# Products that nobody reads, put into three waits of TensorE ahead of the experts

## The chip, the core and the metric

The kernel runs on one core of a Trainium2 chip. The metric is the device time of one launch in microseconds (us). TensorE (PE) multiplies, VectorE (DVE) and ScalarE (ACT) work on tiles, GpSimd (POOL) issues gather and scatter DMAs, SyncE (SP) issues the other DMAs. The profile gives TensorE's granted clock as a share of full speed: 1.00 is 2.4 GHz and 0.50 is 1.2 GHz.

## What is computed

One transformer layer on 8 sequences of 512 tokens with 256 channels: a layer norm, a global latent attention and a local attention (window 64), each with a residual, a layer norm of their sum added to the input, and then a mixture of 8 experts of which each token uses two.

```python
x = x + _layernorm(_L0_attn_ref(_layernorm(x), ...))
...
gate_logits = xs @ gate_w
topw, sel = jax.lax.top_k(gate_logits, K)
...
for i in range(E):
    h = jax.nn.silu(xs @ w1[i]) * (xs @ w3[i])
    out = out + comb[:, i:i + 1] * (h @ w2[i])
```

The second residual adds the layer norm of the experts' sum.

## The kernel before

The program has two blocks, one after the other. In each, every engine has its own instruction list, and the lists meet only through semaphores. Between the blocks all engines meet once: each finishes its list, says so, and GpSimd releases them together (line 296).

The first block, `attend`, walks through 16 items (8 sequences, each with a global and a local attention). An item is cut into steps, and what an engine does at each step is laid down in tables (`places`, `tail_flow`): two score chunks, the products of earlier probabilities with the values (`pv_unit`), projections of later items, and the tail of a sequence whose two attentions are done. That tail is a chain over the engines for each batch `b`: normalise, write the rows for the experts into `Ff` (DVE, line 1112), turn them over on TensorE (`turn_f`, line 758, eight 128x128 transposes), copy them out of PSUM (ACT line 954, DVE line 1121), multiply by the gate (`logits`, line 768, sixteen small products), pick the two best experts (DVE, lines 1126 to 1144), count the places in each expert's region (`ranks`, lines 779 and 781, fourteen small products), work out the slots (DVE `tail_6`, lines 1147 to 1176), and scatter the rows to `xs` in DRAM (POOL, line 612, eight indirect DMAs for a batch). When the last batch's slots are known, DVE makes the table of tiles (`tile_table`, lines 253 to 291), SP and ACT fill the ends of the regions with padding (lines 561 and 962), and SP reads from the table which expert's weights are wanted first (line 567).

TensorE's own list ends with the tails of batches 6 and 7. It does `project_out` (line 724) for the last item, `turn_f(6)`, `logits(6)`, `ranks(6)`, then `turn_f(7)`, `logits(7)`, `ranks(7)`, and reaches the meeting point.

The second block, `experts`, takes tiles of 256 rows. For tile 0 SP loads the rows (`load_x`, line 1336), TensorE turns them over (`turn_x`, line 1401, four transposes into the PSUM tile `XB`), ACT and DVE split them into a high and a low part (`hx` line 1479, `lx` line 1565), and in the same way split the weights (ACT line 1465, DVE line 1551). Then TensorE runs 8 steps a tile: `first` (line 1418, twelve products of 256 columns) and, three steps later, `second` (line 1428, six such products). From there TensorE's list is dense to the end of the experts.

`SC` is the pair of PSUM tiles that hold scores, and `exped` counts the score chunks that ACT has read. `ones_b` is a 128x128 bf16 tile of ones, `ident` the 128x128 f32 identity.

Of the kernel before, what the change touches and what calls it, by code (L numbers as in the profile page):

```python
# [24 lines left out]
P = 128  # L25
B, S, D = 8, 512, 256
# [40 lines left out]
NK = len(ITEMS)  # L67
# [10 lines left out]
CHUNK0 = [sum(KVH * CPG[l] for l, _ in ITEMS[:k]) for k in range(NK + 1)]  # L78


def steps(k):
    return KVH * CPG[ITEMS[max(k, 0)][0] if k < NK else 1]


def after(k, s, kts):


    out = []
    for i in (k - 1, k):
        if 0 <= i < NK:  # L90
            l, past = ITEMS[i][0], s + (steps(i) if i < k else 0)
            for g in range(KVH):
                for kt in kts:
                    last = CPG[l] * g + LAST[l][kt]
                    if last + 2 - last % 2 == past:
                        out.append((i, g, kt))
    return out
# [12 lines left out]
def places(k):  # L110
    return WIDE if steps(k) == 20 else NARROW if k <= 12 else ENDING if k < NK else LAST_OUT


def parts_at(name, k, s):

    return [i for i, at in enumerate(places(k)[name]) if at == s and 0 <= k + 1 < NK]
# [100 lines left out]
def spread(ap, dims):  # L217

    return bass.AP(ap.tensor, ap.offset, [list(ap.ap[0])] + dims)
# [74 lines left out]
def attend(nc, A, dram):  # L294

    with ExitStack() as ctx:
        def sb(name, shape, dt=F32):
            return ctx.enter_context(nc.sbuf_tensor(name, shape, dt))

        def pb(name, shape, dt=F32):  # L300
            return ctx.enter_context(nc.psum_tensor(name, shape, dt))

        def sem(name):
            return ctx.enter_context(nc.semaphore(name))
# [4 lines left out]
        def K(name, rows=P):  # L309
            at, n = CONST[name]  # L310
            return const[0:rows, at:at + n]

        ident = K("ident")

        before_b = sb("before_b", [P, P], BF16)
        ones_b = sb("ones_b", [P, P], BF16)
# [56 lines left out]
        SC = [pb(f"SC{n}", [P, 1024]) for n in range(2)]  # L373
# [27 lines left out]
        scored, exped, pv_done = sem("scored"), sem("exped"), sem("pv_done")  # L401
# [24 lines left out]
        def open_bank(pe, key):  # L426

            n, at = BANK[key]
            if at > 0:
                pe.wait_ge(pr_freed[n], at)  # L430
            return PR[n]

        def done(ins, key):
            ins.then_inc(pr_full[BANK[key][0]], 1)
# [185 lines left out]
        def _(pe):  # L620
            mm, tr = nc.tensor.matmul, nc.tensor.transpose
# [106 lines left out]
            def turn(k, f):  # L728
                l, b = ITEMS[k]
                key = ("turn", k, f)  # L730
                if l == 0:
                    pe.wait_ge(h_ready, b + 1)
                else:
                    for u in two:
                        pe.wait_ge(*freed(("wo", ITEM[(0, b)], u)))
                pr = open_bank(pe, key)
                for t in range(TT):
                    last = tr(pr[:, t * P:(t + 1) * P], Hs[:, b % HRING, t, f * P:(f + 1) * P], ident)
                done(last, key)
# [32 lines left out]
            def ranks(b):  # L772
                key = ("ranks", b)
                pe.wait_ge(picks_ready, b + 1)
                pr = open_bank(pe, key)
                for t in range(TT + 1):
                    out = pr[:, t * E:(t + 1) * E]
                    for s in range(min(t, TT)):
                        last = mm(out, ones_b[:, :], ohb[:, s, :], start=(s == 0), stop=(t == TT and s == TT - 1))
                    if t < TT:  # L780
                        last = mm(out, before_b[:, :], ohb[:, t, :], start=(t == 0), stop=True)
                done(last, key)

            def half(k):
                at = places(k)
                for s in range(steps(k)):
                    units = after(k, s, range(TT))
                    if s == 0 and 0 < k < NK and ITEMS[k][0] > ITEMS[k - 1][0]:
                        pv_unit(*units.pop(0))
                    if 0 <= k < NK and s % 2 == 0:  # L790
                        score_chunk(k, s)
                        score_chunk(k, s + 1)
                    for i, g, kt in units:
                        pv_unit(i, g, kt)
                    if k + 2 < NK and s == at["turn"]:
                        for f in range(DH):
                            turn(k + 2, f)
                    for i in parts_at("parts", k, s):
                        parts(k + 1, PARTS[i])
                    if 0 <= k - 1 < NK and s in at["out"]:  # L800
                        project_out(k - 1, at["out"].index(s))
                    if k + 2 < NK and s in at["project"]:
                        project(k + 2, at["project"].index(s))
                    for f in range(DH):
                        for b in tails_at(f"f_turn{f}", k, s):
                            turn_f(b, f)
                    for b in tails_at("logits", k, s):
                        logits(b)
                    for b in tails_at("ranks", k, s):
                        ranks(b)  # L810

            for k in HALVES:
                half(k)
# [405 lines left out]
def experts(nc, A, dram):  # L1219


    with ExitStack() as ctx:
# [15 lines left out]
        ident = K("ident")  # L1238
# [24 lines left out]
        XB = pb("XB", [P, DH * MT])  # L1263
# [127 lines left out]
        @block.tensor  # L1391
        def _(pe):
            mm = nc.tensor.matmul

            def turn_x(j, r, s):
                pe.wait_ge(x_in[s], 16 * (r + 1))
                if not (isinstance(j, int) and j == 0):
                    pe.wait_ge(x_lo, j)
                for m in range(MT // P):
                    for a in range(DH):  # L1400
                        last = nc.tensor.transpose(XB[:, a * MT + m * P:a * MT + (m + 1) * P],  # L1401
                                                   xg[:, s, m, a * P:(a + 1) * P], ident)
                last.then_inc(x_psum, 1)

            def first(j, s, f):

                n, k, c = FC * j + f, f % RING, slice(f * P, (f + 1) * P)
                if f % 2 == 0:
                    pe.wait_ge(w_lo, NQ * j + f // 2 + 1)
                if f == 0:  # L1410
                    pe.wait_ge(x_lo, j + 1)
                if not (isinstance(n, int) and n < RING):
                    pe.wait_ge(gated, n - RING + 1)
                for i, (hi, lo) in enumerate(((hi1, lo1), (hi3, lo3))):
                    out = HB[k][:, i * MT:(i + 1) * MT]
                    for a in range(DH):
                        for p, (w, x) in enumerate(((hi, hx), (hi, lx), (lo, hx))):
                            last = mm(out, w[:, a, c], x[:, s, a, :], start=(a == 0 and p == 0),  # L1418
                                      stop=(a == DH - 1 and p == 2))
                last.then_inc(h_psum, 1)  # L1420

            def second(j, s, f):

                n, k = FC * j + f, f % RING
                pe.wait_ge(h_lo, n + 1)
                for m in range(MT // P):
                    for p, (h, w) in enumerate(((hh, hi2), (hh, lo2), (lh, hi2))):
                        last = mm(YB[s][:, m, :], h[:, k, m * P:(m + 1) * P], w[:, f, :],  # L1428
                                  start=(f == 0 and m == 0 and p == 0),
                                  stop=(f == FC - 1 and m == MT // P - 1 and p == 2))  # L1430
                last.then_inc(l2_done, 1)

            turn_x(0, 0, 0)

            def tile(j, r, s):
                for f in range(FC):
                    first(j, s, f)
                    if f >= LP:
                        if f == LP and not (isinstance(r, int) and r == 0):
                            pe.wait_ge(y_read, j - UNROLL + 1)  # L1440
                        second(j, s, f - LP)
                    elif not (isinstance(j, int) and j == 0):
                        second(j - 1, (s - 1) % UNROLL, FC - LP + f)
                    if f == 4:
                        nxt = (s + 1) % UNROLL
                        turn_x(j + 1, r if nxt else r + 1, nxt)

            j, _ = tiles(pe, tile)
            for f in range(FC - LP, FC):
                second(j, UNROLL - 1, f)  # L1450
# [281 lines left out]
```

## Time and profile before

| | us |
|---|---|
| three runs: lowest, median, highest | 1314.71, 1315.55, 1316.81 |
| the profiled execution, its own time | 1315.16 |
| its span, first to last instruction | 1311.9 |
| TensorE busy | 1141.6 |
| VectorE busy | 861.0 |
| ScalarE busy | 603.7 |

The mean granted clock is 0.943. The profiled execution's own time is 3.3 us above its span, for the launch around it. A busy time is a sum over the whole span, with waits of very different kinds between, so it doesn't say what bounds a stretch; that is read from the stretch. In a row of the timeline the number in brackets is how long the engine had sat idle ahead of the row's first instruction, and the name behind the arrow is what ended it.

### The profile page before, as it was taken

How to read it: one execution, taken by the hardware profiler on the slowest of the kernel's cores; microseconds unless marked ns; L12 is line 12 of the kernel's file. 1: busy time of each engine (PE TensorE's matmuls, PEld its weight loads, DVE VectorE, ACT ScalarE, POOL GpSimd, SP SyncE). 2: the span in 40 equal slices, each digit the busy share in tenths (PEclk: the TensorE clock that was granted, in tenths of full speed). 3: DMA queues.
4: the chain of work that ended last, by engine and by line, in shares of the span. 5: the costliest groups of instructions: out<-in, count | busy, mean ns of one | idle time of the engine just before them, and what ended most of it. 6: DMA issues, size and time to landing. Idle time of an engine off the chain costs nothing.

```text
span 1311.9 us, 29904 instructions
## 1 busy us (share of the span) xinstructions
PE 1141.6 (87%) x9450; PEld 964.3 (74%) x9450; DVE 861.0 (66%) x2475; ACT 603.7 (46%) x1196; POOL 245.0 (19%) x218
## 2 busy tenths in 40 slices
PE   4699999898989898664499999999999999999961
PEld 3455566565656565543499999999999999999961
DVE  6465567676767767655566766757575767657556
ACT  5477776666666755441222423333232424233216
POOL 4111111122131311233111121112111111112110
PEclk8799999899999998996699999999999999999995
DMA  8687668788786868835714215151414233141144
GB/s 272 167 199 182 155 165 199 160 196 205 173 214 147 218 149 199 233 116 171 252 27 107 49 32 128 32 128 30 122 25 103 56 81 80 32 128 28 31 131 152
DMA packets 106190, 173.03 MB, mean 132 GB/s; under 512 B 9968, under 2 KB 74224, under 8 KB 102000
## 3 DMA queue, kind: packets, MB, share of 16 engines
q1 hardware_dynamic: 90416, 148.66, 43.1%
q0 software_dynamic: 13440, 17.97, 8.0%
q10 hardware_dynamic: 2240, 5.26, 1.0%
q8 instruction: 46, 0.75, 0.3%
q14 instruction: 48, 0.39, 0.1%
HBM read 112.69 MB, written 59.16 MB: 131 GB/s over the span
## 4 chain that ended last, share of the span: by engine, by line
PE 40%; DVE 6%; issue 3%; ACT 1%; DVEq 1%; DMA 0%; ACTq 0%; SPq 0%
PE HB L1418 26%; PE YB L1428 13%; DVE lo L1551 2%; PE XB L1401 1%; DVE prod L1596 1%; DVE hh L1598 1%; DVE lh L1600 1%; ACT hi L1465 1%; DVE got L1615 1%; DVE cst L1623 1%; ACT got L1523 0%; DVEq L1302 0%; DMA xg<-xs 0%; DVE cmv L1627 0%; DVE lx L1565 0%
## 5 line engine op out<-in xcount | busy, mean ns | idle before, releaser
L1418 PE MATMUL HB<-hx,hi 128*128 128x256 f32 x1152 | 326.3, 283 | 1.5 <-DVE lx L1565 1.5
L1418 PE MATMUL HB<-lx,hi 128*128 128x256 f32 x1152 | 322.6, 280 | 0.0
L1418 PE MATMUL HB<-hx,lo 128*128 128x256 f32 x1152 | 322.6, 280 | 0.0
L850 ACT ACTIVATE probs<-SC 128x1024 f32<-128x1024 f32 (+2 forms) x288 | 252.0, 904 | 145.1 <-PE SC L636 87.5
L1504 ACT ACTIVATE gate_s<-HB 128x256 f32<-128x256 f32 x288 | 107.9, 382 | 346.7 <-PE HB L1418 336.5
L1596 DVE TENSOR_TENSOR prod<-gate_s,HB 128x256 f32<-128x256 f32 x288 | 120.8, 420 | 155.5 <-ACT gate_s L1504 109.9
L1418 PEld LDWEIGHTS HB<-hx,hi 128*128 128x128 f32 x1152 | 219.2, 190 | 1.9 <-DVE lo L1551 1.9
L1418 PEld LDWEIGHTS HB<-lx,hi 128*128 128x128 f32 x1152 | 217.7, 189 | 0.0
L1418 PEld LDWEIGHTS HB<-hx,lo 128*128 128x128 f32 x1152 | 217.5, 189 | 0.0
L1380 POOL DMA_INDIRECT ys<-ysb,dest_u x72 | 114.9, 1595 | 542.7 <-ACT ysb L1488 516.1
L1428 PE MATMUL YB<-hi,hh 128*128 128x256 f32 x576 | 163.2, 283 | 13.8 <-issue 10.3
L1428 PE MATMUL YB<-hi,lh 128*128 128x256 f32 x576 | 160.9, 279 | 0.0
L1428 PE MATMUL YB<-lo,hh 128*128 128x256 f32 x576 | 160.7, 279 | 0.0
L636 PE MATMUL SC<-QS,KS 128*128 128x256 f32 x608 | 122.3, 320 | 40.6 <-ACT probs L850 19.7
L636 PEld LDWEIGHTS SC<-QS,KS 128*128 128x128 f32 x608 | 97.4, 201 | 70.6 <-issue 37.8
L703 PE MATMUL OP<-probs,VA 128*32 128x192 f32 (+4 forms) x2048 | 139.8, 392 | 0.0
L1600 DVE TENSOR_TENSOR lh<-prod,hh 128x256 fp32r<-128x256 f32 x288 | 122.5, 425 | 9.8
L1428 PEld LDWEIGHTS YB<-hi,hh 128*128 128x128 f32 x576 | 109.4, 190 | 16.8 <-issue 10.5
L601 POOL TENSOR_TENSOR R<-R,T 128x320 f32<-128x320 f32 x64 | 55.4, 865 | 355.2 <-DVE T L1042 355.2
L1070 DVE STREAM_TRANSPOSE turned<-OP 128x512 f32<-128x512 f32 x64 | 45.7, 713 | 109.2 <-PE OP L703 109.2
L1428 PEld LDWEIGHTS YB<-lo,hh 128*128 128x128 f32 x576 | 109.6, 190 | 0.0
L1428 PEld LDWEIGHTS YB<-hi,lh 128*128 128x128 f32 x576 | 109.0, 189 | 0.0
(162 smaller groups left out, 1623.3 us busy)
## 6 DMA issues: line engine op xcount, KB each, us to landing
QS<-q_stack SPq DMA_DIRECT2D x64, 512.0 KB, 10.4
KS<-k_stack SPq DMA_DIRECT2D x64, 384.0 KB, 8.7
raw<-in_w SPq DMA_DIRECT2D x96, 256.0 KB, 3.4
q_stack<-hl_q SPq DMA_DIRECT2D x64, 256.0 KB
xg<-xs SPq DMA_DIRECT2D x38, 260.0 KB, 2.8
k_stack<-hl_k SPq DMA_DIRECT2D x32, 256.0 KB
ys<-pads SPq DMA_DIRECT2D x1, 4352.0 KB, 18.0
Hs<-in_x SPq DMA_DIRECT2D x8, 512.0 KB, 9.8
```

What stands on the lines that cost most here:

```text
L601: nc.gpsimd.tensor_tensor(R[:, t, :], R[:, t, :], T2[:, t % 2, :], ALU.add).then_inc(rot_ready, 1)
L636: return mm(spread(out[:, at:at + 1], [[stride, HPG], [1, 64]]), KS[:, g, version, kt * P:(kt + 1) * P], spread(q, [[S, HPG], [1, 64]]), s ...
L703: last = mm(OP[32 * h:32 * h + 32, kt * P:kt * P + w], VA[k % VRING][:, kt, g, :], weights(k, g, kt, h), start=(kt == 0 and l == 0), stop= ...
L850: return nc.scalar.activation(spread(probs[:, 0, at:at + 1], dst), spread(SC[c % 2][:, 512 * bank:512 * bank + 1], src), ACT.Exp, scale=SCALE)
L1070: v.transpose(turned[:, :], OP[:, :]).then_inc(op_read, 1)
L1380: nc.gpsimd.indirect_dma_start(dram["ys"], bass.IndirectOffsetOnAxis(ap=dest_u[:, s, m:m + 1], axis=0), ys[:, s, m, :], None, compute_op=A ...
L1418: last = mm(out, w[:, a, c], x[:, s, a, :], start=(a == 0 and p == 0), stop=(a == DH - 1 and p == 2))
L1428: last = mm(YB[s][:, m, :], h[:, k, m * P:(m + 1) * P], w[:, f, :], start=(f == 0 and m == 0 and p == 0), stop=(f == FC - 1 and m == MT // ...
L1504: nc.scalar.activation(gate_s[:, k, :], HB[k][:, 0:MT], ACT.Silu).then_inc(silu_done, 1)
L1551: last = v.tensor_tensor(lo, raw, hi.bitcast(F32), ALU.subtract)
L1596: v.tensor_tensor(prod[:, k, :], gate_s[:, k, :], HB[k][:, MT:2 * MT], ALU.mult).then_inc(gated, 1)
L1600: v.tensor_tensor(lh[:, k, :], prod[:, k, :], hh[:, k, :].bitcast(F32), ALU.subtract).then_inc(h_lo, 1)
```

## The change

A function `keep_warm(n)` is added to TensorE's list in the first block. It waits until ACT has read the last scores, then issues n bf16 products of the ones tile with a row of 512 ones into the first score tile, which nobody reads any more. It is called with 28 behind `ranks(6)` and with 60 behind `ranks(7)`. In the second block sixteen f32 products of the identity with itself go into the first 128 columns of `XB` ahead of `turn_x` of tile 0, which writes over them. No other engine's list changes, and no instruction of TensorE is moved or taken out.

```diff
+            def keep_warm(n):
+
+                pe.wait_ge(exped, CHUNK0[NK])
+                for _ in range(n):
+                    mm(SC[0][:, 0:512], ones_b[:, :], spread(ones_b[:, 0:1], [[0, 512]]), start=True, stop=True)
+
             def half(k):
...
                     for b in tails_at("ranks", k, s):
                         ranks(b)
+                        if b >= B - 2:
+                            keep_warm(28 if b == B - 2 else 60)
...
+            for _ in range(16):
+                mm(XB[:, 0:P], ident, ident, start=True, stop=True)
             turn_x(0, 0, 0)
```

TensorE's list around the first addition, as a difference against the kernel before (L758 is `turn_f(7)`, L768 `logits(7)`, and L788 the new product):

```order
 L781 MATMUL PR<-ohb,before_b 128x8
 L779 MATMUL PR<-ohb,ones_b 128x8 x4
+L788 MATMUL SC<-ones_b 128x512 x28
 L758 MATMUL PR<-const,Ff 128x128 x8
 L768 MATMUL PR<-gate,FT 128x8 x8
```

The 28 products now stand between `ranks(6)` and `turn_f(7)`. The same list of the changed kernel, from the end of `ranks(7)` to the first products of the experts (the branches are the way into the second block, whose line numbers stand eight or ten higher than before):

```order
L781 MATMUL PR<-ohb,before_b 128x8
L779 MATMUL PR<-ohb,ones_b 128x8 x4
L788 MATMUL SC<-ones_b 128x512 x60
L296 UNCONDITIONAL_BRANCH
L1399 UNCONDITIONAL_BRANCH
L1442 MATMUL XB<-const 128x128 x16
L1409 MATMUL XB<-const,xg 128x128 x4
L1426 MATMUL HB<-hx,hi 128x256
```

The 60 products stand ahead of the meeting point, and the 16 behind it, ahead of `turn_x`.

## Rows read from the trace of the kernel before

**Rows 1.** Windows: stretch, its length, busy us of each engine, granted clock, DMA

```profile
585.99:590.14 4.15, 0.04 (x4) 0.00 (x0) 3.98 (x14) 0.50 (x2) 3.23 (x4) 1.00 0.78 226
590.14:593.55 3.41, 3.38 (x8) 2.75 (x9) 1.39 (x4) 0.00 (x0) 0.66 (x1) 0.50 0.95 264
593.55:600.38 6.83, 4.79 (x33) 4.21 (x32) 4.47 (x24) 2.98 (x7) 0.00 (x0) 1.00 1.08 368
600.38:642.73 42.35, 7.72 (x57) 6.71 (x57) 23.55 (x108) 8.07 (x17) 15.36 (x16) 0.50 0.47 154
642.73:648.16 5.43, 5.43 (x25) 5.43 (x26) 3.40 (x9) 1.07 (x3) 0.00 (x0) 0.50 1.00 390
648.16:654.00 5.84, 5.84 (x54) 5.84 (x52) 4.80 (x12) 2.99 (x7) 0.00 (x0) 1.00 0.72 286
```

**Rows 2.** Timeline of TensorE, 590 to 643 us: start, length, what

```profile
590.17 5.37 PE L724 MATMUL PR<-WO,OT 128*128 128x256 f32 x16 [4.14 <-DVE OT L1082]
595.38 1.04 PE L758 MATMUL PR<-const,Ff 128*128 128x128 f32 x8
597.20 1.92 PE L768 MATMUL PR<-gate,FT 128*128 128x8 f32 x16 [0.79 <-ACT FT L954]
...
601.62 0.25 PE L779 MATMUL PR<-ohb,ones_b 128*128 128x8 bf16 x4
610.09 1.97 PE L758 MATMUL PR<-const,Ff 128*128 128x128 f32 x8 [8.22 <-DVE Ff L1112]
612.89 3.56 PE L768 MATMUL PR<-gate,FT 128*128 128x8 f32 x16 [0.83 <-issue]
...
618.95 0.25 PE L779 MATMUL PR<-ohb,ones_b 128*128 128x8 bf16 x4
640.11 1.12 PE L1401 MATMUL XB<-const,xg 128*128 128x128 f32 x4 [20.91 <-DMA xg<-xs]
```

**Rows 3.** Instructions of line 296, the meeting of the engines: ns, start

```profile
L296 POOLq DRAIN  x1: 15342/15342/15342, 620.8 to 620.8; - x1
...
L296 SPq DRAIN  x1: 13/13/13, 633.9 to 633.9; - x1
...
L296 PEldq EVENT_SEMAPHORE  x1: 51/51/51, 636.3 to 636.3; - x1
```

**Rows 4.** Timeline of GpSimd: last scatter of batch 6, first and last of batch 7

```profile
617.85 0.96 POOL L612 DMA_INDIRECT xs<-Ff,slot_u  x1 [0.30 <-issue]
...
621.03 0.96 POOL L612 DMA_INDIRECT xs<-Ff,slot_u  x1 [2.23 <-DVE slot_u L1176]
...
629.88 0.96 POOL L612 DMA_INDIRECT xs<-Ff,slot_u  x1 [0.30 <-issue]
```

**Rows 5.** Timeline of the other engines from the meeting to tile 0

```profile
636.41 3.23 ACT L1465 ACTIVATE hi<-raw 128x512 fp32r<-128x512 f32 x6 [16.91 <-PEq L296]
637.27 1.62 SPq L1336 DMA_DIRECT2D xg<-xs  x2
638.11 3.70 DVE L1551 TENSOR_TENSOR lo<-raw,hi 128x512 fp32r<-128x512 f32 x6 [8.55 <-ACT hi L1465]
...
641.26 0.60 ACT L1479 ACTIVATE hx<-XB 128x512 fp32r<-128x512 f32 x1 [1.62 <-PE XB L1401]
...
641.89 0.69 DVE L1565 TENSOR_TENSOR lx<-XB,hx 128x512 fp32r<-128x512 f32 x1
```

**Rows 6.** The chain that ended last, start of the experts: start, us, what

```profile
642.73 8.23 PE HB L1418 x48
...
653.77 0.44 PE XB L1401 x4
654.21 1.39 PE HB L1418 x12
```

**Rows 7.** Windows as in the first group, behind the last product of the experts

```profile
1283.21:1286.45 3.24, 0.00 (x0) 0.00 (x0) 0.36 (x2) 2.99 (x8) 1.48 (x1) 1.00 0.00 0
1286.45:1290.00 3.55, 0.00 (x0) 0.00 (x0) 3.06 (x12) 3.52 (x10) 1.63 (x2) 0.50 0.66 70
```

## The prediction

> **What bounds the kernel here.** I read the windows with their granted clock first. The experts run without a gap at a clock of 1.00 (2.4 GHz) from 648.16 us on, but the whole stretch ahead of them, from 600.38 to 648.16, shows 0.50 (1.2 GHz), and in its first 42.35 us TensorE is busy for 7.72 only [rows 1]. So I ask which of TensorE's work in that stretch lies on the path, and what it would take at 1.00.
>
> The timeline of TensorE shows the three waits [rows 2]: 8.22 us between `ranks(6)`, which ends at 601.87, and `turn_f(7)` at 610.09; 20.91 us between `ranks(7)`, which ends at 619.20, and `turn_x` at 640.11; the meeting of the engines lies in this second one, so the 60 fall ahead of it and the 16 behind it. The same work stands there at both clocks: eight transposes take 1.04 us at 595.38 and 1.97 at 610.09, sixteen gate products 1.92 at 597.20 and 3.56 at 612.89.
>
> The meeting is released at 636.3 [rows 3]. SP was there at 633.9, TensorE since 619; last is POOL, whose drain runs from 620.8 for 15.34 us, to 636.2. POOL's list is the eight scatters of batch 7 from 621.03, which waited 2.23 us for the slots [rows 4], so `logits(7)` is on the path to the meeting. Behind it two chains meet at `lx`, 641.89: the load of the rows, `turn_x` and `hx`, ending at 641.86, and the split of the first weights by ACT and DVE, ending at 641.81 [rows 5]. The first product of the experts follows at 642.73, 6.43 after the release, and from there TensorE sets the time [rows 1, 6].
>
> How the clock moved is read from the same windows. It rose 3.4 us after `project_out` began (590.17 to 593.55) and 5.4 us after the experts began (642.73 to 648.16) [rows 1, 2]. It fell 4.15 us after TensorE had gone idle at 585.99 and 3.24 after it had at 1283.21, and 4.8 us after the end of `project_out` at 595.54, although transposes and gate products ran in that time [rows 1, 2, 7]. I use a rise after 3.4 to 5.4 us of dense work, 4.4 in the middle, and a fall 3.2 to 4.8 us after its end.
>
> **The change part by part.** The price of a product of 512 columns isn't in the trace for this shape. Products of 256 columns take 5.43/25 = 0.217 us each at half clock and 1.39/12 = 0.116 at full [rows 1, 6]; twice that is 0.43 and 0.23.
>
> *The 28.* They start at 601.87, at half clock. With a rise after 4.4 us, 10.2 of them have run; the other 17.8 take 4.1 us, and the end is 610.4. With 3.4 and 5.4 it is 609.9 and 610.8. `turn_f(7)` could start at 610.09, so they delay it by 0.3 us (0 to 0.7).
>
> *What it gives.* `turn_f(7)` at full clock saves 1.97 - 1.04 = 0.93 us, `logits(7)` 3.56 - 1.92 = 1.64 if the clock holds. With the 0.83 us of copies between them [rows 2], logits then run from 612.3 to 614.2, up to 3.8 us after the last of the 28; with a fall after 3.2 us the last part runs at half clock and costs 0.6. So the slots come earlier by 0.93 + 1.64 - 0.3 = 2.3 us, at worst by 1.3. POOL can't use all of it: the last scatter of batch 6 lets the next start at 617.85 + 0.96 + 0.30 = 619.11, which is 1.92 before 621.03 [rows 4]. SP's way to the meeting hangs on the same slots through the table of tiles and has 2.4 us of slack [rows 3]. I take 1.7 us, between 1.3 and 1.92 and nearer to the cap, and so a release at about 634.5.
>
> *The 60.* They start about 617 (619.20 - 2.3). With a rise after 4.4 us they take 4.4 + 49.8 x 0.23 = 15.9 us and end at 632.8, with 5.4 at 633.2, and with the clock still up 13.8 us, at 630.7. All lie ahead of the release, which they therefore don't move; nobody waits for them but the meeting. Cost: 0, the cover being POOL's scatters and drain.
>
> *The 16.* The nearest rows are transposes of the same 128x128 f32 shape: 1.97/8 = 0.25 us at half clock, 1.04/8 = 0.13 at full [rows 2]. That makes 2.1 us at full clock and 3.9 at half, beside the 3.8 us from the release to `turn_x` (636.3 to 640.11), in which the row load lands. Cost: 0 to 0.1.
>
> *`turn_x`.* Four transposes take 0.44 us at full clock and 1.12 at half [rows 2, 6]. Next late is the weight split, which ends 0.05 us ahead of `hx`: the gain is 0.05.
>
> *The start of the experts.* The first 48 products took 8.23 us and would take 48 x 0.116 = 5.6 at full clock, so 2.6 us are at stake if ACT and DVE keep up. But between the last of the 16 and the first product of the experts lies a new gap. If the 16 run at full clock, they end 2.1 us after the release, and the first product comes at 6.4: 4.3 us with nothing but four transposes. Of the three falls above (3.2, 4.15, 4.8) two are shorter. So I expect that the clock has dropped again when the experts start, and that they pay for a rise once more, 4.4 us in the middle against 5.43 here. Half of the difference is 0.5; I count 0.3 of it, as the executions of the kernel before will not all have had the long one. The ends are 0 and 2.6.
>
> A rule of the Trainium skill bears on that gap. "TensorE: Matmul & The Clock Gate", Part 4, says of transposes that the full clock "doesn't engage for transpose-mode (it doesn't count as PE-busy the same way)". By it the four transposes don't break the gap, the clock drops and the time is the forecast below; if they counted as work, there would be two gaps of about 2 us in place of one, the clock would hold, and the time would be that of the first rival. The rows agree in so far as the clock fell 4.8 us after `project_out` in spite of eight transposes, but the gate products stand there too, so no row shows the transposes alone.
>
> **The sum.** -1.7 (release) - 0.05 - 0.3 = -2.05 us. The profiled execution took 1315.16, so 1313.1; it lies 0.4 under the median of the runs, 1315.55, from which the same sum gives 1313.5. I say 1313.3.
>
> **The rivals.**
> *The clock holds to the experts.* For it: it held for 4.8 us once, and if the clock has dropped before the 16, they run at half clock, end about 3.9 us after the release and lift it just before the experts, 2.5 us ahead, which is less than every fall seen. Against it: two of three falls are shorter than the gap of 4.3. Then 1.9 + 0.05 + 2.6 = 4.5 us go: 1310.6 from the profiled execution, 1311.0 from the median, 1310.8.
>
> *The gain is gone before it is used.* The rise comes as the 28 end and the clock drops before the gate products, so that 0.93 less 0.7 of delay is left, or POOL's drain, of whose 15.3 us the last 5.3 follow the end of the last scatter [rows 3, 4], doesn't move with the scatters; and the experts start at half clock as before. Then about 1315.3.
>
> *Slower: products of ones don't raise the clock.* It decides at the meeting, which TensorE reaches last if the rise takes over 8 us (13.8 + 0.465 times the rise is then more than the 17.5 us there are). If it never comes, the 28 take 28 x 0.43 = 12.0 us and end at 613.9, 3.8 late; `ranks(7)` ends at 623.0, and the 60 take 25.8 and end at 648.8, 12.5 us after the old release. The result is 1327.7. Against it: every dense stretch of products in the rows raised the clock within 5.4 us. For it: the rows hold no product of this shape and no constant data.
>
> **How the numbers follow.** A measurement of this kernel can tell about 0.2% (2.6 us) from no change, which puts the border at 1312.9. Forecast 0.54, clock held 0.30, gain gone 0.10, slower 0.06. Faster: the held clock, and 0.08 of the forecast's own spread (its gain reaches 1.92 + 0.05 + 0.7 with a short rise): 0.38. Slower: 0.06. Within: 0.56. The forecast's own range is 1312.3 to 1314.6; the range to give reaches from the held clock, 1310.6, to the lost gain, 1315.6, and leaves out the slower rival and what noise adds at both ends.
>
> **What would show it.** In the profile of the changed kernel: a clock of 1.00 from about 606 us, `turn_f(7)` of some 1.04 us starting no later than 610.8 and gate products near 1.92; scatters of batch 7 from about 619.2; a release near 634.5 with POOL still last and the 60 over by 633.2; the 16 over before the row load lands; and the first product of the experts 6.4 us after the release, at half clock. The forecast is wrong if the 60 end after POOL's drain, if the drain's end stays at 636, or if the first 48 products of the experts take about 5.6 us in place of some 7.6.

## The result, and the profile after

The change makes the kernel faster: 1310.47 us (median of 15 runs, 1307.55 to 1318.19) against 1317.18 for the kernel before (15 runs beside it, 1314.19 to 1323.07). The ratio is 0.9954, 95% interval 0.9937 to 0.9971, which is 6.1 us. Forecast was a gain of 2.25 us against the 1315.55 that was known then.

The profiled execution of the change took 1313.78 us with a span of 1311.9, the same span as before. But its last `project_out` starts at 598.10 us, and before it started at 590.17 [rows 2]: in the attentions, which the change doesn't touch, this execution was 7.9 us later. So I compare distances from that start. The timeline of TensorE in the changed kernel (start, length, what; records that the trace misses make 27 of 28 and 58 of 60):

```profile
598.10 5.41 PE L724 MATMUL PR<-WO,OT 128*128 128x256 f32 x16 [4.14 <-DVE OT L1090]
...
610.04 7.50 PE L788 MATMUL SC<-ones_b 128*128 128x512 bf16 x27 [0.24 <-issue]
617.38 1.03 PE L758 MATMUL PR<-const,Ff 128*128 128x128 f32 x8
619.25 1.92 PE L768 MATMUL PR<-gate,FT 128*128 128x8 f32 x16 [0.83 <-ACT FT L962]
...
624.15 14.25 PE L788 MATMUL SC<-ones_b 128*128 128x512 bf16 x58 [0.24 <-issue]
641.75 3.81 PE L1442 MATMUL XB<-const 128*128 128x128 f32 x32 [3.35 <-PEq L296]
645.40 0.62 PE L1409 MATMUL XB<-const,xg 128*128 128x128 f32 x4
```

`turn_f(7)` and `logits(7)` now take 1.03 and 1.92 us, where they took 1.97 and 3.56 [rows 2]. The 16 products stand there as 32 records, take 3.81 us and end at 645.56.

The windows of the changed kernel (stretch, length, busy us by engine, granted clock, DMA) from the 28 products to the first 5.6 us of the experts:

```profile
610.04:617.54 7.50, 7.50 (x29) 3.20 (x29) 6.03 (x27) 0.50 (x2) 1.21 (x2) 0.80 0.21 71
617.54:624.15 6.61, 3.34 (x39) 3.01 (x38) 3.32 (x24) 2.01 (x3) 5.08 (x6) 0.93 0.33 117
624.15:638.40 14.25, 14.19 (x58) 5.98 (x58) 8.64 (x42) 0.07 (x1) 9.06 (x10) 0.91 0.75 246
638.40:641.75 3.35, 0.00 (x0) 0.03 (x1) 0.00 (x0) 0.02 (x1) 0.00 (x0) 1.00 0.00 0
641.75:645.40 3.65, 3.65 (x32) 3.65 (x33) 1.97 (x4) 3.22 (x6) 0.00 (x0) 1.00 0.39 87
645.40:647.88 2.48, 0.62 (x6) 0.41 (x5) 2.44 (x6) 1.82 (x4) 0.00 (x0) 1.00 0.98 319
647.88:653.50 5.62, 5.62 (x48) 5.62 (x49) 4.95 (x13) 2.94 (x7) 0.00 (x0) 1.00 1.02 412
```

Before, the clock was 0.50 in all of this and for the first 5.43 us of the experts [rows 1]. Now it is 1.00 from the end of the 60 on, through the wait, the 16, `turn_x` and the gap behind it, and the experts start at full clock. In this execution the clock held over a wait of 3.35 us with nothing in it, ahead of the 16; in others it didn't, as the experiments show.

The instructions of line 296 in the changed kernel (ns, start):

```profile
L296 POOLq DRAIN  x1: 15946/15946/15946, 625.5 to 625.5; - x1
...
L296 PEldq DRAIN  x1: 4083/4083/4083, 634.3 to 634.3; - x1
L296 SPq DRAIN  x1: 13/13/13, 638.6 to 638.6; - x1
...
L296 PEldq EVENT_SEMAPHORE  x1: 51/51/51, 641.6 to 641.6; - x1
```

POOL is still last at the meeting [rows 3]. TensorE's drain ends at 638.4, 3.2 us ahead of the release.

The third difference is at the other end of the kernel. The chain that ended last, in the kernel before, behind the last `first` of the experts (start, us, what; "issue" is time in which TensorE waited for nothing that the profile shows):

```profile
1269.25 0.44 DVE lh L1600
1269.69 9.31 issue
1279.00 4.20 PE YB L1428 x18
```

and in the changed kernel:

```profile
1272.07 0.44 DVE lh L1610
1272.51 4.81 issue
1277.32 1.65 PE YB L1436 x6
1278.96 1.53 issue
1280.49 2.73 PE YB L1436 x12
```

The 18 products of `second` that close TensorE's list stand behind the loop over the tiles and behind two more rounds of three tiles, each done only if it is wanted (`tiles`, lines 1291 to 1295 of the kernel before). Line 1401 ran 148 times, four times a tile and for one tile ahead, so 36 of the 39 tiles were done and the second of these rounds was jumped over. TensorE issued none of the 18 for 9.31 us; now it waits 4.81, does six, waits 1.53 and does twelve.

Each kernel was profiled once more among the experiments. The second executions stand below as e5_again and e11_change. The distances, in us, from both executions of each:

| stretch | before | change | difference of the means |
|---|---|---|---|
| start of `project_out` to the release | 46.13, 46.48 | 43.50, 43.94 | -2.6 |
| release to the first product of the experts | 6.43, 6.26 | 6.28, 7.51 | +0.55 |
| from there to the end of the last `first` | 625.28, 624.38 | 622.96, 622.80 | -1.95 |
| from there to TensorE's last product | 15.18, 13.80 | 12.37, 12.63 | -2.0 |
| the rest of the span | 28.71, 28.66 | 28.69, 28.66 | 0.0 |
| sum | 721.73, 719.58 | 713.80, 715.54 | -6.0 |

The sum agrees with the 6.1 us of the runs.

### The profile page after: what moved, and what is told of

Read it like the earlier page. It is cut to its first block, busy times and chain, and to the rows that moved or that the text cites. A ratio compares the mean times of both kernels' runs of the same rounds, so it can differ in the third digit from the quotient of the medians.

```text
span 1311.9 us, 30141 instructions
## 1 busy us (share of the span) xinstructions
PE 1170.6 (89%) x9567; PEld 977.0 (74%) x9570; DVE 860.6 (66%) x2475; ACT 603.5 (46%) x1196; POOL 244.9 (19%) x218
## 4 chain that ended last, share of the span: by engine, by line
PE 40%; DVE 6%; issue 2%; ACT 1%; DVEq 1%; ACTq 0%
PE HB L1426 26%; PE YB L1436 13%; DVE lo L1561 2%; DVE prod L1606 1%; PE XB L1409 1%; DVE hh L1608 1%; ACT hi L1475 1%; DVE lh L1610 1%; DVE got L1625 1%; DVE cst L1633 1%; ACT got L1533 0%; DVEq L1310 0%; DVE cmv L1637 0%; ACT L1522 0%; DVE lx L1575 0%
## 5 line engine op out<-in xcount | busy, mean ns | idle before, releaser
L703 PE MATMUL OP<-probs,VA 128*32 128x192 f32 (+4 forms) x2048 | 144.4, 403 | 0.0
```

The lines of the kernel that those rows point to most:

```text
L703: last = mm(OP[32 * h:32 * h + 32, kt * P:kt * P + w], VA[k % VRING][:, kt, g, :], weights(k, g, kt, h), start=(kt == 0 and l == 0), stop= ...
```

## The experiments

Two theories stood against each other. A: the clock is what pays, at the tail of batch 7 and at the start of the experts, and the wait behind the loop merely differed between two executions. B: the inserted code shifts all code behind it, and that changes the wait behind the loop whatever the products do.

The runs beside each kernel are those of the kernel before on the same chip. "Release" is counted from the start of `project_out`, "first 48" is the time of the experts' first 48 products, "wait" the time behind the loop in which TensorE issues nothing.

| run | ratio to before, interval | release | release to first product | first 48 | wait |
|---|---|---|---|---|---|
| e1_tiny | 1.0001 (0.9981 to 1.0020) | 45.18 | 9.56 | 7.90 | 4.35 + 3.17 |
| e2_only28 | 0.9945 (0.9924 to 0.9966) | 44.13 | 6.32 | 7.50 | 4.19 |
| e3_no16 | 0.9940 (0.9916 to 0.9964) | 44.32 | 6.43 | 7.51 | 4.68 |
| e4_only16 | 0.9963 (0.9940 to 0.9986) | 45.68 | 7.54 | 5.70 | 4.32 |
| e5_again | one execution | 46.48 | 6.26 | 7.17 | 7.97 |
| e6_tiny28 | 0.9976 (0.9959 to 0.9993) | 46.20 | 6.22 | 8.03 | 4.42 |
| e7_shift | 0.9945 (0.9924 to 0.9965) | 44.03 | 6.19 | 5.89 | 4.12 |
| e8_28and16 | 0.9957 (0.9936 to 0.9978) | 44.47 | 8.70 | 5.70 | 4.60 |
| e9_period | 0.9982 (0.9965 to 0.9998) | 44.41 | 7.49 | 5.89 | 9.01 |
| e10_100 | one execution | 51.05 | 7.39 | 7.33 | 5.07 |
| e11_change | 0.9951 (0.9927 to 0.9974) | 43.94 | 7.51 | 5.69 | 4.29 + 2.31 |
| e12_shift | 0.9943 (0.9920 to 0.9966) | 44.26 | 6.23 | 5.89 | 4.39 |

**The same code without the multiplying.**

```diff
-                    mm(SC[0][:, 0:512], ones_b[:, :], spread(ones_b[:, 0:1], [[0, 512]]), start=True, stop=True)
+                    mm(SC[0][:, 0:8], ones_b[:, :], ones_b[:, 0:8], start=True, stop=True)
...
-                mm(XB[:, 0:P], ident, ident, start=True, stop=True)
+                mm(XB[:, 0:8], ident, ident[:, 0:8], start=True, stop=True)
```

> All 104 added products stay where they are, but each has 8 columns in place of 512 or 128: the same code with hardly any multiplying. Theory A (the clock is what pays, at the tail of batch 7 and at the start of the experts; the shorter wait behind the experts' loop, 6.3 us in place of 9.3, differs from execution to execution): clock 0.50 from ranks(6) into the experts, release 46 us after the start of project_out as before, first 48 products of the experts 7.3 to 8.4 us, time within 1 us of before. Rival B (the added code moves what follows in the instruction memory, and that shortens the wait behind the loop): the same at the release and the experts, but the wait behind the loop is 6 to 7 us again and the time 2.6 us less than before.

Ratio 1.0001. The wait behind the loop has the two parts of the change (4.35 and 3.17 us), which speaks for B. But this control carried a cost that I hadn't foreseen: the 16 narrow f32 products are 32 weight loads of 0.217 us at half clock, together 6.96 us, so the first product came 9.56 us after the release in place of 6.35. The ratio holds this cost as well as any gain, and no theory is decided by it alone.

**One part alone.** The 28 alone, the 28 and 60 without the 16, and the 16 alone:

```diff
-                        if b >= B - 2:
-                            keep_warm(28 if b == B - 2 else 60)
+                        if b == B - 2:
+                            keep_warm(28)
...
-            for _ in range(16):
-                mm(XB[:, 0:P], ident, ident, start=True, stop=True)
```

> Only the 28 products behind ranks(6); no 60, no 16. Theory A: turn_f(7) and logits(7) at full clock as in the change, release 43 to 44 us after the start of project_out (46.1 before), experts start at half clock (first 48 products 7.3 to 8.4 us), time 2 to 2.6 us less than before. Rival B: 2.6 us less again, some 5 us in all. If POOL's drain doesn't follow the scatters, the release stays at 46.

```diff
-            for _ in range(16):
-                mm(XB[:, 0:P], ident, ident, start=True, stop=True)
```

> The 28 and the 60, without the 16 in the second block. Theory A: between the end of the 60 and the first product of the experts lie some 10 us with four transposes, the clock drops, first 48 products 7.3 to 8.4 us: the same time as with the 28 alone, so the 60 bring nothing by themselves. Rival (the 60 carry the clock over): first 48 products about 5.6 us and the time of the change.

```diff
-                        if b >= B - 2:
+                        if b >= B:
```

> Only the 16 products of the identity ahead of turn_x; no 28, no 60. They begin at half clock. Theory A: 32 passes at about 0.22 us until the clock rises after 3.4 to 5.4 us, then 0.12; they end 5 to 6 us after the release, so turn_x is 1 to 2 us late, but the experts run at full clock from their first product (first 48 products 5.6 us): release 46 us after the start of project_out, time 0.5 to 1.5 us less than before. Rival (a clock that isn't up already isn't lifted by the 16): experts at half clock and turn_x 3 us late, 3 us more than before.

The 28 alone bring the release from 46.3 to 44.1, close to the expected 43 to 44, and leave the experts' start at half clock (7.50). Without the 16 the 60 change nothing there (7.51): windows of half a microsecond in that run show the clock at 0.50 from 632.4 us, which is 2.4 us after the 60 had ended and 3.8 us before the transposes of `turn_x` began, to 642.7. The 16 alone begin at half clock, the first product of the experts is 1.2 us late (7.54 after the release, 6.35 before), and the experts run at full clock from there (5.70). All three also have a single wait of 4.2 to 4.7 us behind the loop, which A didn't expect. And the 28 alone (0.9945) and the 28 with the 60 (0.9940) are no slower than the whole change (0.9954): what they leave at the experts' start they gain behind the loop. So the ratios don't rank the parts as long as the code behind them lies at different places.

**The kernel before again, and 28 products that do nothing.** The first is the kernel before unchanged. The second is the run with the 28 alone, with the 8 columns of e1_tiny.

> The kernel before once more, profiled in another execution. If the wait behind the experts' loop is set by where the code lies, it is 9.3 us again, within 1 us, and the end of the span comes 721 to 723 us after the start of project_out. If it varies from execution to execution, it may be anything from 4 to 10 us.

> Only 28 added products, of 8 columns each, behind ranks(6): the code of the run with the 28 alone, without its multiplying. Clock theory: nothing but about 1 us of products in a wait, time within 1 us of before. Placement theory: clock 0.50, release 46 us after the start of project_out and the experts' start as before, but the wait behind the loop 4.2 us as in the run with the 28 alone, so about 5 us (0.4%) less than before, from products that do nothing at all.

The wait of the kernel before is 7.97 us in this execution, 9.31 in the first, a little more apart than the 1 us expected. With 28 products of 8 columns, 0.9 us of work inside an 8 us wait, it is one of 4.42. The end of that run's chain:

```profile
1270.30 0.44 DVE lh L1608
1270.73 4.42 issue
1275.15 4.21 PE YB L1436 x18
```

Release and experts' start are those of before (46.20, 8.03), and the ratio is 0.9976 (0.9959 to 0.9993): 3.2 us (0.9 to 5.4) come from products that raise no clock and that nobody reads. For the wait behind the loop B holds; the expected 5 us were more than was measured, though within the interval. What A says of the release and of the experts' start holds beside it. This run has as many instructions as the one with the 28 alone and nearly the same wait, so the two differ by the multiplying only: from the start of `project_out` to the end of the span they take 716.70 and 714.03 us, and the clock that the 28 raise is worth 2.7 us in these two profiles.

**Where the code lies.** 20 further products of 8 columns behind the 60, then 8:

```diff
             for k in HALVES:
                 half(k)
+            for _ in range(20):
+                mm(SC[0][:, 0:8], ones_b[:, :], ones_b[:, 0:8], start=True, stop=True)
```

> The change, and 20 products of 8 columns behind the 60: some 40 instructions more on TensorE's list, worth 0.6 us of a wait. Placement theory: the last 18 products of the experts no longer straddle a piece of code (4.81 us, six products, 1.53 us, twelve products in the change), the wait is one of 4 to 5 us, and the kernel is 1.5 to 2 us faster than the change, 8 us faster than before. Clock theory alone: the time of the change.

> The change, and 8 products of 8 columns behind the 60 (20 in the run before this). If code comes in pieces of 16 KB, 256 instructions of 64 bytes, and the 240 instructions of the change (88 products of two instructions, 32 passes of two) leave the start of a piece some 12 instructions behind the start of the last 18 products, then 16 more put it just ahead of them again, as in the kernel before: the wait behind the loop is 8 to 10 us again, and the kernel 3 to 4 us slower than with 20. If any further shift helps, the wait is 4 to 5 us.

A bf16 product is two instructions, a weight load and a multiplication, and an f32 product four, as the records show (29960 instructions in the trace of e6_tiny28, 29904 before), so the change adds 56 + 120 + 64 = 240; with 20 more products it is 280, with 8 it is 256. With 20 there is one wait of 4.12 us. With 8, which are 24 instructions fewer, the long wait is back, and the ratio goes from 0.9945 to 0.9982:

```profile
1271.14 0.44 DVE lh L1612
1271.57 9.01 issue
1280.58 4.22 PE YB L1438 x18
```

So a shift by 256 instructions acts like a shift by none. The DMA queues of two stretches, from the end of `lh` to the next product (queue, kind, packets, MB, share), show what arrives in them. First the 9.31 us of the kernel before, then the 4.39 us of e12_shift:

```profile
q8 instruction: 2, 0.03, 1.3%
q14 instruction: 3, 0.02, 0.7%
```

```profile
q8 instruction: 1, 0.02, 1.3%
q14 instruction: 2, 0.02, 0.9%
```

Two packets on queue 8 in the long wait, one in the short one, beside loads of `ys` rows on queue 1 that take 69.8% and 99.1% of the DMA engines in these stretches. The Trainium skill, "Runtime: NRT & Kernel Launch", section "Instruction fetch mechanics", says that code is fetched in blocks of 16 KiB or 256 instructions, mostly hidden as long as it is executed in sequence, and that a taken branch to a block outside the window stalls until the block is there. The trace agrees as far as it goes: queue 8 moves about 0.016 MB a packet (46 packets, 0.75 MB in the whole kernel before), and the long wait is back after 256 instructions. That queue 8 carries TensorE's code shows in the totals: with 176 or more instructions added to TensorE's list alone it moves 47 packets, and queue 14 stays at 48. And the count goes with the wait in all fourteen executions: two packets of queue 8 in the three long waits and in the three that come in two parts, one in each of the eight short ones. That TensorE stands still for these packets is the reading of all this; no record names it.

**The 60, and too many of them.** The 28 and 16 without the 60 (the first part of the diff of e2_only28), and 100 in place of 60:

> The change without the 60. The 16 then begin at half clock, as in the run with the 16 alone: turn_x 1 us late (7.3 to 7.6 us from the release to the first product of the experts in place of 6.3), but the first 48 products at full clock, 5.6 to 5.9 us; release 43.5 to 44.2 us after the start of project_out; wait behind the loop 4 to 5 us. So the 60 are worth 1.1 us here, by letting the 16 start at full clock. If they are worth nothing, the 16 start at full clock here too.

```diff
-                            keep_warm(28 if b == B - 2 else 60)
+                            keep_warm(28 if b == B - 2 else 100)
```

> 100 products in place of the 60, to find the price of too many: they take 24 to 26 us, TensorE reaches the meeting last, 50.5 to 52 us after the start of project_out, and the release follows at once, 7 to 8 us later than in the change. The first 48 products still take 5.6 to 5.9 us. If the release stays at 43.5 to 44, TensorE's list doesn't hold the meeting.

Without the 60 the 16 begin at half clock and take 6.67 us, and the first product comes 8.70 us after the release. But this isn't the price of the 60 alone. With the 16 and without the 60 the two executions have 7.54 and 8.70; with both, and 60 as in the change, five executions have 6.28, 7.51, 6.19, 7.49 and 6.23. On the mean that is 1.4 us, near the 1.1 expected, and two of the five had lost the clock at the 16 in spite of the 60. The ratio (0.9957) doesn't differ from the change's. With 100 TensorE is last, and the release comes at 51.05, 7.3 us later than the mean of the change. There the clock didn't hold: the row load landed 1.36 us after the 16 had ended and `turn_x` waited for it, the gap became longer, and the clock fell 0.6 us after the first product had begun (first 48: 7.33). The expected 5.6 to 5.9 missed that.

**The change and the shift once more, on one chip.**

> The change once more, beside the next run on the same chip: release 43.5 to 44 us after the start of project_out, first 48 products 5.9 us, wait behind the loop in two pieces of together 6 to 7.5 us, time 0.45% under before.

> The change with 20 products of 8 columns behind the 60 once more: all as in the change, but one wait of 4 to 5 us behind the loop: 2 us less than the change on the same chip. If the medians of the two differ by less than 1 us, the placement gain is lost among the other differences between executions.

In e11_change the 16 took 5.44 us, because the clock fell in the 2.35 us of waiting ahead of them; the first product came 1.2 us later after the release, the rest is as in the first profile. The two rows of this execution:

```profile
620.13 15.05 PE L788 MATMUL SC<-ones_b 128*128 128x512 bf16 x60
637.53 5.44 PE L1442 MATMUL XB<-const 128*128 128x128 f32 x32 [2.35 <-PEq L296]
```

In e9_period the 16 began at full clock behind a gap of 2.06 us, lost it 0.8 us later and took 5.44 us too. It held over 3.35 us in the first profile of the change and over 2.27 in e12_shift. So the length of a gap of 2 to 3.4 us doesn't say by itself whether the clock holds; what does was not examined.

The ratios of e11_change and e12_shift are 0.9951 and 0.9943. The profiles from `project_out` to the end of the span give 715.54 for the change and 712.46 for the shift, and 713.80 and 711.83 in the other executions, 2.5 us apart in the mean; the intervals of the runs overlap widely, so that the shift beats the change is shown by the profiles and not by the times. The same holds for the 60 and the 16: the shift (712.46 and 711.83) is 1.9 us below the 28 alone (714.03), at nearly the same wait behind the loop, while the ratios of the two can't be told apart.

## Why the prediction came out as it did

The kernel moved the way that was forecast, but of the 6.0 us the forecast had 2.05, and the change is beyond the 0.2% within which the likeliest case had put it. The 1310.47 us lie close to the first rival's 1310.8, and that is in part luck: 2.0 of the 6.0 us come from the wait behind the loop, which neither the forecast nor a rival had. Point by point:

- *The 28 and the tail of batch 7*: right. A rise while the 28 run, `turn_f(7)` and `logits(7)` at 1.03 and 1.92 us, the 28 over in about the time `turn_f` could start. In the profiled execution of the change POOL went from batch 6's scatters to batch 7's with 0.30 us of issue and no wait for the slots, which is the cap of that step. The release gained 2.6 where the step had 1.7, between 1.3 and 1.92. Part of it isn't the change's: in that execution batch 6's scatters started 17.93 us after `project_out` (616.03), before 18.82 (608.99), as the load of `Xres`, for which DVE waits ahead of them, landed earlier. The 28 alone gave 2.2 (44.13 against 46.3). Over all executions the step comes out nearly as it stood: 45.18 to 46.48 us, 45.93 in the mean, in the five in which the 28 are missing or have 8 columns, and 43.50 to 44.47, 44.13 in the mean, in the eight that have them, without the one in which TensorE is last. That is 1.8.
- *The 60 hide under POOL's drain and cost nothing*: right; they take 14.25 us and end 3.2 us ahead of the release. With 100 the cover is gone and the price is 7.3 us.
- *The price of the 16*: this step failed. I priced an f32 product like a transpose of the same shape, 0.13 us at full clock. The trace before showed that it isn't one: `project_out` has eight products in the list and sixteen records in the timeline [rows 2], two for each product. The 16 take 3.81 us, not 2.1. That filled the wait up to `turn_x`, and the gap in front of the experts became 2.3 us (645.56 to 647.88) in place of 4.3.
- *The clock drops before the experts*: wrong, and most likely it follows from the step above. A gap of 2.3 us is shorter than every fall in the rows [rows 1, 7], and the first 48 products took 5.89 us in place of 8.23 [rows 6]. By the prediction's own sign (about 5.6 us in place of some 7.6) the forecast is wrong here. This is the first rival, "the clock holds to the experts", which had 0.30; its price for the experts, 2.6, compares with the 1.95 of the means. The other way that it names, a clock lost before the 16 that they raise again, was seen in e11_change, where they took 5.44 us in place of its 3.9. In all seven executions with the 16 and a gap of 1.9 to 2.3 us behind them the experts ran at full clock, and in e10_100, with 3.5 us, the clock fell. But the fall of 3.2 to 4.8 us that the prediction used was too long: in e11_change and e3_no16 the clock fell 2.4 us after the 60 had ended, with nothing in between. That it held over the gap ahead of the experts is shown, then, and not why. The rule of the Trainium skill on transposes ("TensorE: Matmul & The Clock Gate", Part 4) is tested by no run here: in e3_no16 the clock had fallen 3.8 us before the transposes began.
- *What the sum left out*: 2.0 us behind the loop. The row of the kernel before was there to read (TensorE idle for 9.31 us with no one to wait for), and "no instruction is moved" was true of the order and not of the place in memory.
- *The slower rival*, products of ones that don't raise the clock: excluded by the windows of the change.

These differences make up the way from 2.05 to 6.0: -0.9 at the release, -1.65 for the experts, -2.0 at the end, and +0.6 from the release to the experts, where the 16 started at half clock in one of two executions and the 0.05 of `turn_x` didn't come.

## What to carry to other kernels

Filling waits of TensorE pays where its work behind the wait is on the path, and only if the last filler ends shortly before that work: a gap of 1.9 to 2.3 us ahead of the experts kept the clock here, the 6.1 us of e3_no16 lost what the 60 had raised, and between 2 and 3.4 us ahead of the 16 it went both ways. A filler that runs past the wait costs what it overruns. Count the records of each filler in the timeline and not the products in the list. And a change that adds or removes instructions needs a control of the same length that does nothing, since the code behind it moves: here such a control was worth 3.2 us by itself, and without it the clock would have been given credit for the wait behind the loop.

## What the runs showed of the hardware that was not expected

The wait behind the loop went with the shift of the code modulo 256 instructions: 9.31, 7.97 and 9.01 us at shifts of 0 and 256, 4.1 to 5.1 us at six other shifts (eight executions), and in two parts, together 6.3 to 7.5 us, in the three executions shifted by 240. That a piece of code ends inside the last 18 products there is a reading of the break after the sixth.

Records of 8 columns with f32 weights didn't raise the clock although TensorE's weight loads ran back to back: in e1_tiny 32 of them took 6.96 us at half clock throughout, and the experts behind them started at half clock too. The same 32 with 128 columns raised it after 3.5 us in e4_only16 and 6.0 in e8_28and16.

Executions of one kernel differ by some 9 us (1314.19 to 1323.07 in one set of the kernel before), and ahead of the last `project_out`, where all the kernels are alike, the fourteen profiles differ by as much: it started between 588.08 and 598.10 us. What decides it was not examined.
